# Block 7's transpose on TensorE, and three reorderings on GpSimd and VectorE, in a gated cross-attention and expert kernel

## The chip, the cores and the metric

The kernel runs on one core of a Trainium2 chip. The time is the device time of the program in microseconds; lower is better. A core has five engines that run their own instruction streams and meet at semaphores: TensorE (PE in the profile; its weight loads are PEld), VectorE (DVE), ScalarE (ACT), GpSimd (POOL) and SyncE (SP), which here issues the DMAs.

## What is computed

For each of 8 batch blocks x (256 x 1024) and ctx (256 x 1024), in float32:

```python
# attention part: t from ctx, p from layernorm(x), g from ctx
t, p, g = Wt @ ctx, Wp @ layernorm(x), Wg @ ctx
att = sum(p_group * g_group)                    # one number per group, 8 groups of 32 rows
y = Wz_group @ (att * t_group)
x = x + tanh(g_xattn) * (groupnorm(y) * gn_w + gn_b + ctx)
# expert part: 64 experts of rank 8, the best 16 weighted by a softmax
h = layernorm(x)
gate = softmax over the 16 best of (h @ Wq.T) @ keys.T
x = x + tanh(g_ffn) * 2 * ((h @ A.T) * gate) @ B.T
```

## The kernel before

A block has 2 tiles (t = 0, 1) of 128 rows and 1024 columns, in two halves of 512. To keep float32 accuracy, each operand of a product is split into a high and a low part (names ending in _hi and _lo), and a product is the sum of three: high by high, high by low, low by high.

The attention part of block n needs: the gram of x and ctx from transposed loads (`gram`, operands xT and cT), corrected for the mean of x (`gram_fix`, `M_high`, `M_low`, with x_rs = 1/deviation of x from `x_root`), `n_product`, the product u of the folded weights and ctx (`u_product`, low part of ctx from `c_low`), its statistics, group sums (`group_means`, `group_att_var`), `slopes`, and `w_tiles`, which writes the new x into uw (w_done). `w_tiles` adds what `scale_ctx` (ScalarE) and `x_add` (GpSimd) made of c_sb and x_sb: scaled ctx plus x. The expert part needs the new x transposed (hT), the A product (`z_product`), the choice of experts (`gate`, 11 small VectorE operations ending in zg), zT, and the B products (`out_product`, 4 per block), added to uw by `add_out` and stored.

Everything is written by hand, in one order per engine. The rounds b = 2 to 6 run the expert part of block b beside the attention part of block m = b + 1 and the gram of block b + 2. What the steps of the change touch:

- The transpose of the new x. For blocks 0 to 2 TensorE does it: `hT(t, n)` makes 8 transposes of 128x128 into t_ps; ScalarE's `hT_high` copies the high part, VectorE's `hT_low` takes the low part. From block 3 on (`turned_h`) the tile goes to DRAM and back in another arrangement (`write_w`, `read_w` on SP), and VectorE transposes in 32x32 squares (`hT_turn`, L856), then `hT_low`.
- GpSimd's order in round 2's neighbourhood: the low parts of xT, cT for block 3, `c_low(3)` (L388), `x_root(3)` (L409), `w_root(2)` (L417, L421: 1/deviation of the new x, from `w_square` on ScalarE, L542), then `x_add(3)` (L403) and the low parts of block 4 (L369). GpSimd works in pieces of 512 columns.
- `load_x(m + 1)` on SP waits, tile by tile, for xt_done, which `x_add(m)` signals, since there is one x_sb.
- VectorE's statistics of x: `x_row_stats` (L730, waits for the load), `x_moments` (L735, L737 x_ve, L738). In rounds 2 to 5 the row statistics of block m + 1 stand between gate(0, b) and gate(1, b), the moments further down.
- `u_product` (L1132) of block m has four uses of a w_ps bank, in the order 2, 3, 0, 1; uses 0 and 1 wait for zg of gate(1, b), since its A product lies in those banks.

Of the kernel before, what the change touches and what calls it, by code (L numbers as in the profile page):

```python
# [6 lines left out]
def flamingo_block(nc, x, ctx, xT, cT, wt, wzT, wpT, wg, aT, bT, wq, keysT, norms, out):  # L7
# [16 lines left out]
    KH = KD // 2  # L24
# [10 lines left out]
    with ExitStack() as stack:  # L35
# [138 lines left out]
        def per_tile(n, t):  # L174
            return T * n + t + 1
# [32 lines left out]

        def turned_h(n):

            return n >= 3

        def turned_z(t, n):
            return 2 <= n < NB - 1 and not (t == 1 and n == NB - 2)
# [130 lines left out]
        def _(pool):  # L345
# [38 lines left out]
            def c_low(n):  # L384
                for t in range(T):
                    pool.wait_ge(c_hi_s, per_tile(n, t))
                    for cols in pieces():
                        last = pool.tensor_tensor(c_lo[:, t, cols], c_sb[n % 2][:, t, cols],  # L388
                                                  c_hi[:, t, cols].bitcast(f32), ALU.subtract)
                    last.then_inc(c_lo_s, 1)  # L390
# [24 lines left out]
            def w_root(n):  # L415
                pool.wait_ge(w_squared, per_tile(n, T - 1))
                step(pool.tensor_tensor(w_ve[:, :], w_sq[:, :], eps[:, :], ALU.add))  # L417
                settle()
                if n > 1:
                    pool.wait_ge(zg_done, per_tile(n - 1, T - 1))  # L420
                pool.tensor_tensor(w_rs[:, :], w_ve[:, :], minus_half[:, :], ALU.pow).then_inc(w_rstd, 1)  # L421
# [28 lines left out]
            cT_low(0, 3)  # L450
            y_root(2)
            xT_low(1, 3)
            pool.wait_ge(w_done, per_tile(2, T - 1))
            cT_low(1, 3)
            c_low(3)
            x_root(3)
            w_root(2)
            for m in range(3, NB):
                x_add(m)
                if m + 1 < NB:  # L460
                    for h in range(NH):
                        xT_low(h, m + 1)
                        cT_low(h, m + 1)
                    x_root(m + 1)
                y_root(m)
                if m + 1 < NB:

                    pool.wait_ge(w_done, per_tile(m, T - 1))
                    c_low(m + 1)
                w_root(m)  # L470
# [232 lines left out]
        def _(dve):  # L703
# [292 lines left out]
            x_stats(3)  # L996
            gram_fix(3)
            M_low(3)
            minus_means(3)
            hT_low(1, 2)  # L1000
            add_out(3, 1)
            for b in range(2, NB - 1):
                m = b + 1
                gate(0, b)
                if b < NB - 2:
                    for t in range(T):
                        x_row_stats(t, m + 1)
                    gate(1, b)
                u_statistics(m, (1,))
                att_reduce(m)  # L1010
                u_statistics(m, (0,))
                group_deviation(m)
                if b < NB - 2:
                    x_moments(m + 1)
                slopes(m, lambda: zT_turn(0, b))
                w_tiles(m, (0,))
                zT_low(0, b)
                w_tiles(m, (1,))
                if b < NB - 2:
                    zT_turn(1, b)  # L1020
                    zT_low(1, b)
                    minus_means(m + 1)
                    gram_fix(m + 1)
                    M_low(m + 1)
                    add_out(0, b)
                    add_out(1, b)
                    hT_turn(0, m)
                    add_out(2, b)
                    hT_turn(1, m)
                    add_out(3, b)  # L1030
                else:
                    gate(1, b)
                    add_out(0, b)
                    zT_low(1, b)
                    add_out(1, b)
                    hT_turn(0, m)
                    add_out(2, b)
                    hT_turn(1, m)
                    add_out(3, b)
            gate(0, NB - 1)  # L1040
            zT_low(0, NB - 1)
            gate(1, NB - 1)
# [6 lines left out]
        def _(pe):  # L1049
# [261 lines left out]
            for b in range(2, NB - 1):  # L1311
                m = b + 1
                z_product(0, b)
                if b < NB - 2:
                    z_product(1, b)
                    u_product(m, {1: lambda: n_product(m)})
                    gram(m + 1, {(0, 3): lambda: group_means(m), (0, 6): lambda: group_att_var(m),
                                 (1, KH): lambda: ctx_sums(m + 1)})
                    out_product(0, b)
                    out_product(1, b)  # L1320
                    out_product(2, b)
                    out_product(3, b)
                else:
                    u_product(m, {1: lambda: n_product(m)})
                    z_product(1, b, {(1, 0): lambda: group_means(m), (KH - 1, 0): lambda: group_att_var(m)})
                    out_product(0, b)
                    out_product(1, b, {2: lambda: zT(1, b)})
                    out_product(2, b)
                    out_product(3, b)

            last_n = NB - 1
            z_product(0, last_n)
            pe.wait_ge(out_added, per_use(last_n - 1, USES - 1))
            z_product(1, last_n, {(KD - 2, 0): lambda: zT(0, last_n)})
            out_product(0, last_n)
# [58 lines left out]
```

## Time and profile before

| | us |
|---|---|
| median of 3 runs | 326.19 (325.48 to 326.62) |
| the profiled execution | 325.48 |
| its span | 323.7 |
| TensorE busy | 317.5 (98%) |
| VectorE busy | 245.7 (76%) |
| ScalarE busy | 173.6 (54%) |
| GpSimd busy | 165.9 (51%) |

The granted clock of TensorE is 1.00 in every stretch of the span, the higher of its two levels, 2.4 GHz. Busy shares are means over the whole span. The profiled execution is the fastest of the three runs; about 1.8 us of its time lie outside the span. "Idle before" names what ended an engine's idle time.

### The profile page before, as it was taken

How to read it: one execution, taken by the hardware profiler on the slowest of the kernel's cores; microseconds unless marked ns; L12 is line 12 of the kernel's file. 1: busy time of each engine (PE TensorE's matmuls, PEld its weight loads, DVE VectorE, ACT ScalarE, POOL GpSimd, SP SyncE). 2: the span in 40 equal slices, each digit the busy share in tenths (PEclk: the TensorE clock that was granted, in tenths of full speed). 3: DMA queues.
4: the chain of work that ended last, by engine and by line, in shares of the span. 5: the costliest groups of instructions: out<-in, count | busy, mean ns of one | idle time of the engine just before them, and what ended most of it. 6: DMA issues, size and time to landing. Idle time of an engine off the chain costs nothing.

```text
span 323.7 us, 5501 instructions
## 1 busy us (share of the span) xinstructions
PE 317.5 (98%) x1944; PEld 287.3 (89%) x1944; DVE 245.7 (76%) x635; ACT 173.6 (54%) x296; POOL 165.9 (51%) x156
## 2 busy tenths in 40 slices
PE   7999999999999999999999999999999999999995
PEld 6588998899988999898999899898999889989984
DVE  0777897595588836888987798887987798789362
ACT  2579845676256485286536648176555654354110
POOL 0174699199464969239581668429591580010000
PEclk9999999999999999999999999999999999999999
DMA  7999900980640595149951899228962632181102
GB/s 242 410 389 395 373 4 15 335 300 1 206 186 14 183 308 186 59 132 269 398 214 32 274 345 352 69 99 264 365 249 65 226 134 88 44 256 71 65 32 97
DMA packets 27946, 62.68 MB, mean 194 GB/s; under 512 B 2432, under 2 KB 12288, under 8 KB 27920
## 3 DMA queue, kind: packets, MB, share of 16 engines
q1 hardware_dynamic: 27568, 62.14, 54.4%
q8 instruction: 15, 0.25, 0.3%
q10 hardware_dynamic: 352, 0.20, 0.2%
q14 instruction: 11, 0.09, 0.1%
HBM read 46.34 MB, written 15.99 MB: 193 GB/s over the span
## 4 chain that ended last, share of the span: by engine, by line
PE 91%; DMA 4%; DVE 1%; SPq 1%; ACT 1%; issue 1%; ACTq 0%; DVEq 0%
PE z_ps L1213 20%; PE w_ps L1243 18%; PE w_ps L1132 12%; PE w_ps L1213 12%; PE z_ps L1083 9%; PE w_ps L1250 9%; DMA c_sb<-in_ctx 4%; PE t_ps L1160 2%; PE z_ps L1062 2%; PE w_ps L1083 2%; PE t_ps L1190 2%; DVE c_lo L936 1%; PE t_ps L1227 1%; PE z_ps L1160 1%; PE z_ps L1145 1%
## 5 line engine op out<-in xcount | busy, mean ns | idle before, releaser
L1243 PE MATMUL w_ps<-B_hi,zT_hi 128*128 128x512 f32 x128 | 50.8, 397 | 0.0
L1243 PE MATMUL w_ps<-B_lo,zT_hi 128*128 128x512 f32 x128 | 50.0, 391 | 0.0
L369 POOL TENSOR_TENSOR xT_lo<-xT_in,xT_hi 128x512 fp32r<-128x512 f32 x24 | 30.6, 1297 | 20.4 <-ACT xT_hi L481 17.6
L403 POOL TENSOR_TENSOR c_sb<-c_sb,x_sb 128x512 f32<-128x512 f32 x28 | 36.2, 1326 | 7.2 <-ACT c_sb L577 7.2
L388 POOL TENSOR_TENSOR c_lo<-c_sb,c_hi 128x512 fp32r<-128x512 f32 x24 | 30.3, 1293 | 14.3 <-DVE uw L835 14.3
L531 ACT ACTIVATE uw<-w_ps,neg_u 128x512 f32<-128x512 f32 x32 | 20.1, 684 | 28.8 <-DVE neg_u L780 28.8
L1213 PE MATMUL z_ps<-A_hi,hT_hi 128*128 128x288 f32 x160 | 34.6, 298 | 0.2 <-ACT hT_hi L548 0.2
L1250 PE MATMUL w_ps<-B_hi,zT_lo 128*128 128x512 f32 x128 | 34.3, 390 | 0.0
L1213 PE MATMUL z_ps<-A_lo,hT_hi 128*128 128x288 f32 x160 | 34.0, 294 | 0.0
L548 ACT ACTIVATE hT_hi<-t_ps 128x512 fp32r<-128x512 f32 x32 | 18.5, 598 | 28.8 <-DVE t_ps L856 22.4
L369 POOL TENSOR_TENSOR cT_lo<-cT_in,cT_hi 128x512 fp32r<-128x512 f32 x24 | 30.6, 1299 | 2.4 <-DVE uw L835 2.4
L1250 PEld LDWEIGHTS w_ps<-B_hi,zT_lo 128*128 128x128 f32 x128 | 24.0, 188 | 5.1
L1243 PEld LDWEIGHTS w_ps<-B_hi,zT_hi 128*128 128x128 f32 x128 | 24.1, 188 | 4.5
L1243 PEld LDWEIGHTS w_ps<-B_lo,zT_hi 128*128 128x128 f32 x128 | 24.1, 188 | 4.5
L914 DVE SCALAR_TENSOR_TENSOR uw<-w_ps,tg,uw 128x512 f32<-128x512 f32 x32 | 23.3, 744 | 4.9 <-PE w_ps L1250 4.6
L1213 PEld LDWEIGHTS z_ps<-A_hi,hT_hi 128*128 128x128 f32 x160 | 25.9, 188 | 1.1 <-ACT hT_hi L548 0.4
L730 DVE BATCH_NORM_STATS2 x_st<-x_sb 128x6 f32<-128x512 f32 x32 | 19.9, 679 | 8.1 <-DMA x_sb<-in_x 8.1
L1213 PEld LDWEIGHTS z_ps<-A_lo,hT_hi 128*128 128x128 f32 x160 | 25.8, 189 | 0.0
L409 POOL TENSOR_TENSOR x_rs<-x_ve,minus_half 128x2 f32<-128x2 f32 x8 | 5.6, 702 | 37.4 <-DVE x_ve L737 37.4
L1213 PE MATMUL z_ps<-A_hi,hT_lo 128*128 128x288 f32 x160 | 24.7, 297 | 0.0
L775 DVE BATCH_NORM_STATS2 u_st<-w_ps 128x6 f32<-128x512 f32 x32 | 21.2, 690 | 3.3 <-PE w_ps L1132 3.3
L1083 PE MATMUL z_ps<-cT_hi,xT_hi 128*128 128x256 f32 x80 | 23.7, 297 | 0.0
(165 smaller groups left out, 843.0 us busy)
## 6 DMA issues: line engine op xcount, KB each, us to landing
c_sb<-in_ctx SPq DMA_DIRECT2D x16, 512.0 KB, 7.6
x_sb<-in_x SPq DMA_DIRECT2D x16, 512.0 KB, 7.8
xT_in<-in_xT SPq DMA_DIRECT2D x14, 512.0 KB, 6.9
cT_in<-in_cT SPq DMA_DIRECT2D x14, 512.0 KB, 8.0
out_block<-uw SPq DMA_DIRECT2D x14, 512.0 KB, 5.6
w_through<-uw SPq DMA_DIRECT2D x10, 512.0 KB, 3.2
c_sb<-w_through SPq DMA_DIRECT2D x10, 512.0 KB, 4.2
z_through<-zg_sb SPq DMA_DIRECT2D x9, 256.0 KB, 2.3
```

The source lines that it names most:

```text
L369: last = pool.tensor_tensor(lo[:, chunks, :], came[:, chunks, :], hi[:, chunks, :].bitcast(f32), ALU.subtract)
L388: last = pool.tensor_tensor(c_lo[:, t, cols], c_sb[n % 2][:, t, cols], c_hi[:, t, cols].bitcast(f32), ALU.subtract)
L403: last = pool.tensor_tensor(c_sb[n % 2][:, t, cols], c_sb[n % 2][:, t, cols], x_sb[:, t, cols], ALU.add)
L531: act.activation(uw[n % 2][:, t, cols], w_ps[k][:, :], ACT.Identity, bias=neg_u[:, t:t + 1]).then_inc(u_copied, 1)
L730: step(dve.bn_stats(x_st[:, t, 6 * h:6 * h + 6], x_sb[:, t, h * HALF:(h + 1) * HALF]))
L775: step(dve.bn_stats(u_st[:, t, 6 * h:6 * h + 6], w_ps[k][:, :]))
L914: dve.scalar_tensor_tensor(uw[n % 2][:, t, cols], w_ps[k][:, :], tg2[:, 0:1], uw[n % 2][:, t, cols], ALU.mult, ALU.add).then_inc(out_added, 1)
L1083: last = pe.matmul(gram_bank(n, t)[:, 0:C], a[:, k, t * P:(t + 1) * P], c[:, k, :], start=(k == 0 and a is xT_hi and c is cT_hi), stop=(k ...
L1132: last = pe.matmul(w_ps[k][:, :], w[:, c, rows], v[:, c, cols], start=(c == 0 and w is Wu_hi and v is c_hi), stop=(c == T - 1 and w is Wu_lo))
L1213: last = pe.matmul(banks[i][:, 0:ZH], (hT_lo if low else hT_hi)[:, t, k * P:k * P + P], w[:, k, i * ZH:(i + 1) * ZH], start=(k == 0 and no ...
L1243: pe.matmul(w_ps[k][:, :], zT_hi[:, t, row], w[:, j, cols], start=(j == 0 and w is B_hi), stop=False)
L1250: last = pe.matmul(w_ps[k][:, :], zT_lo[:, t, j * P:(j + 1) * P], B_hi[:, j, cols], start=False, stop=(j == KN - 1))
```

## The change

- Block 7 is no longer turned through DRAM: `turned_h` is true for blocks 3 to 6 alone. SP's two writes and two reads for it go, VectorE's four transposes too. TensorE gets hT(0, 7) ahead of the last out product of block 6, and hT(1, 7) inside the A product of block 7, tile 0. VectorE takes the low part of tile 0 ahead of add_out(2, 6) and that of tile 1 behind add_out(3, 6).
- On GpSimd, cT_low(1, 3) no longer waits for w_done of block 2, and c_low(3) moves behind x_root(3) and w_root(2).
- On VectorE, minus_means(3) moves behind hT_low(1, 2) and add_out(3, 1).
- In rounds 2 to 5, the moments of x of block m + 1 move from behind group_deviation(m) to directly behind the row statistics, ahead of gate(1, b).

```diff
--- before.py
+++ after.py
@@ -208,7 +208,7 @@
 
         def turned_h(n):
 
-            return n >= 3
+            return 3 <= n < NB - 1
 
         def turned_z(t, n):
             return 2 <= n < NB - 1 and not (t == 1 and n == NB - 2)
@@ -450,11 +450,10 @@
             cT_low(0, 3)
             y_root(2)
             xT_low(1, 3)
-            pool.wait_ge(w_done, per_tile(2, T - 1))
             cT_low(1, 3)
-            c_low(3)
             x_root(3)
             w_root(2)
+            c_low(3)
             for m in range(3, NB):
                 x_add(m)
                 if m + 1 < NB:
@@ -996,22 +995,19 @@
             x_stats(3)
             gram_fix(3)
             M_low(3)
-            minus_means(3)
             hT_low(1, 2)
             add_out(3, 1)
+            minus_means(3)
             for b in range(2, NB - 1):
                 m = b + 1
                 gate(0, b)
                 if b < NB - 2:
-                    for t in range(T):
-                        x_row_stats(t, m + 1)
+                    x_stats(m + 1)
                     gate(1, b)
                 u_statistics(m, (1,))
                 att_reduce(m)
                 u_statistics(m, (0,))
                 group_deviation(m)
-                if b < NB - 2:
-                    x_moments(m + 1)
                 slopes(m, lambda: zT_turn(0, b))
                 w_tiles(m, (0,))
                 zT_low(0, b)
@@ -1033,10 +1029,10 @@
                     add_out(0, b)
                     zT_low(1, b)
                     add_out(1, b)
-                    hT_turn(0, m)
+                    hT_low(0, m)
                     add_out(2, b)
-                    hT_turn(1, m)
                     add_out(3, b)
+                    hT_low(1, m)
             gate(0, NB - 1)
             zT_low(0, NB - 1)
             gate(1, NB - 1)
@@ -1326,10 +1322,11 @@
                     out_product(0, b)
                     out_product(1, b, {2: lambda: zT(1, b)})
                     out_product(2, b)
+                    hT(0, m)
                     out_product(3, b)
 
             last_n = NB - 1
-            z_product(0, last_n)
+            z_product(0, last_n, {(KH - 1, 0): lambda: hT(1, last_n)})
             pe.wait_ge(out_added, per_use(last_n - 1, USES - 1))
             z_product(1, last_n, {(KD - 2, 0): lambda: zT(0, last_n)})
             out_product(0, last_n)
```

TensorE at the end of block 6's B products and in block 7's A product, tile 0. Before (the last product of each kind is L1250, the A product L1213):

```order
L1250 MATMUL w_ps<-B_hi,zT_lo 128x512 [waits zT_lo_s]
L1250 MATMUL w_ps<-B_hi,zT_lo 128x512 x3
L1213 MATMUL z_ps<-A_hi,hT_hi 128x288 [waits hT_hi_s]
L1213 MATMUL z_ps<-A_hi,hT_hi 128x288
...
L1213 MATMUL z_ps<-A_lo,hT_hi 128x288 x2
L1213 MATMUL z_ps<-A_hi,hT_lo 128x288 [waits hT_lo_s]
L1213 MATMUL z_ps<-A_hi,hT_lo 128x288 x7
```

And now:

```order
L1186 MATMUL t_ps<-ident,uw 128x128 [waits zT_lo_s,w_done]
L1186 MATMUL t_ps<-ident,uw 128x128 x3
L1186 MATMUL t_ps<-ident,uw 128x128 [waits va_read,w_done]
L1186 MATMUL t_ps<-ident,uw 128x128 x3
L1239 MATMUL w_ps<-B_hi,zT_hi 128x512 [waits u_copied,zT_hi_s]
...
L1209 MATMUL z_ps<-A_lo,hT_hi 128x288 x2
L1186 MATMUL t_ps<-ident,uw 128x128 [waits hT_lo_s,w_done]
L1186 MATMUL t_ps<-ident,uw 128x128 x3
L1186 MATMUL t_ps<-ident,uw 128x128 [waits hT_lo_s,w_done]
L1186 MATMUL t_ps<-ident,uw 128x128 x3
L1209 MATMUL z_ps<-A_hi,hT_lo 128x288 [waits hT_lo_s]
L1209 MATMUL z_ps<-A_hi,hT_lo 128x288 x7
```

Twice 8 transposes (t_ps from uw) stand in TensorE's row, the first ahead of the last out product, the second between the high and the low half of the A product's first part.

GpSimd between xT_low(1, 3) and x_add(3), the piece of difference:

```order
 L369 TENSOR_TENSOR xT_lo<-xT_in,xT_hi 128x512
-L369 TENSOR_TENSOR cT_lo<-cT_in,cT_hi 128x512 [waits cT_hi_s,w_done]
+L369 TENSOR_TENSOR cT_lo<-cT_in,cT_hi 128x512 [waits cT_hi_s]
 L369 TENSOR_TENSOR cT_lo<-cT_in,cT_hi 128x512
+L409 TENSOR_TENSOR x_rs<-x_ve,minus_half 128x2 [waits x_var]
+L417 TENSOR_TENSOR w_ve<-w_sq,eps 128x2 [waits w_squared]
+L421 TENSOR_TENSOR w_rs<-w_ve,minus_half 128x2 [waits zg_done,pool_step]
 L388 TENSOR_TENSOR c_lo<-c_sb,c_hi 128x512 [waits c_hi_s]
 L388 TENSOR_TENSOR c_lo<-c_sb,c_hi 128x512
 L388 TENSOR_TENSOR c_lo<-c_sb,c_hi 128x512 [waits c_hi_s]
 L388 TENSOR_TENSOR c_lo<-c_sb,c_hi 128x512
```

The four pieces of c_low(3) stood ahead of the two roots and stand behind them now, directly ahead of x_add(3).

VectorE in round 2, between gate(0, 2) and gate(1, 2) (whose first operation writes sc). Before:

```order
L904 SCALAR_TENSOR_TENSOR zg_sb<-z_ps,g_scale,eg 128x224
L730 BN_STATS x_st<-x_sb 128x6 [waits x_in0]
L730 BN_STATS x_st<-x_sb 128x6
L730 BN_STATS x_st<-x_sb 128x6 [waits x_in1]
L730 BN_STATS x_st<-x_sb 128x6
L879 TENSOR_SCALAR sc<-w_ps,w_rs 128x64 [waits z_done,w_rstd]
L881 MAX top_a<-sc 128x8 [waits dve_step]
```

And now:

```order
L903 SCALAR_TENSOR_TENSOR zg_sb<-z_ps,g_scale,eg 128x224
L729 BN_STATS x_st<-x_sb 128x6 [waits x_in0]
L729 BN_STATS x_st<-x_sb 128x6
L729 BN_STATS x_st<-x_sb 128x6 [waits x_in1]
L729 BN_STATS x_st<-x_sb 128x6
L734 BN_AGGR x_mv<-x_st 128x2 [waits dve_step]
L734 BN_AGGR x_mv<-x_st 128x2
L736 TENSOR_SCALAR x_ve<-x_mv 128x2 [waits dve_step]
L737 TENSOR_SCALAR neg_x<-x_mv 128x2
L878 TENSOR_SCALAR sc<-w_ps,w_rs 128x64 [waits z_done,w_rstd]
L880 MAX top_a<-sc 128x8 [waits dve_step]
```

The four operations of x_moments(4) came in ahead of the gate. Rounds 3 to 5 have the same.

## Rows read from the trace of the kernel before

**Rows 1.** The page's part 4: the chain that ended last, by engine.
```profile
PE 91%; DMA 4%; DVE 1%; SPq 1%; ACT 1%; issue 1%; ACTq 0%; DVEq 0%
```
**Rows 2.** Waits of TensorE: line, releaser, us in total, times, longest.
```profile
PE w_ps L1257 <- POOL ident L350: 1.6, 1, 1.6
PE z_ps L1145 <- ACT zg_sb L519: 1.0, 1, 1.0
PE z_ps L1213 <- ACT hT_hi L548: 0.2, 1, 0.2
```
**Rows 3.** Chain in order of time: start us, us, what; A products.
```profile
69.22 2.12 PE z_ps L1213 x16
71.34 0.89 PE t_ps L1190 x8
72.24 4.25 PE z_ps L1213 x32
...
153.16 6.24 PE z_ps L1213 x48
...
295.68 6.38 PE z_ps L1213 x48
```
**Rows 4.** Timeline of VectorE: start, us, line, operation, shapes, count, idle before.
```profile
18.58 2.30 DVE L936 TENSOR_TENSOR c_lo<-c_sb,c_hi 128x1024 fp32r<-128x1024 f32 x1 [1.27 <-ACT c_hi L499]
...
101.49 2.27 DVE L835 SCALAR_TENSOR_TENSOR uw<-uw,slope,c_sb 128x1024 f32<-128x1024 f32 x1
```
**Rows 5.** Timeline of TensorE's weight loads at hT(0, 2), u_product(3), u_product(4).
```profile
103.81 0.49 PEld L1190 LDWEIGHTS t_ps<-ident,uw 128*128 128x128 f32 x3
...
132.82 0.19 PEld L1132 LDWEIGHTS w_ps<-c_hi,Wu_hi 128*128 128x128 f32 x1
...
169.53 0.19 PEld L1132 LDWEIGHTS w_ps<-c_hi,Wu_hi 128*128 128x128 f32 x1
```
**Rows 6.** Timeline of GpSimd, 100 to 132 us.
```profile
100.14 2.54 POOL L369 TENSOR_TENSOR xT_lo<-xT_in,xT_hi 128x512 fp32r<-128x512 f32 x2
...
107.55 5.05 POOL L388 TENSOR_TENSOR c_lo<-c_sb,c_hi 128x512 fp32r<-128x512 f32 x4
...
113.48 0.69 POOL L421 TENSOR_TENSOR w_rs<-w_ve,minus_half 128x2 f32<-128x2 f32 x1
116.84 5.04 POOL L403 TENSOR_TENSOR c_sb<-c_sb,x_sb 128x512 f32<-128x512 f32 x4 [2.67 <-ACT c_sb L577]
```
**Rows 7.** Timeline of ScalarE, 111 to 116 us.
```profile
112.67 0.19 ACT L542 ACTIVATION_READ_ACCUMULATOR stage<-uw 128x1 f32 x1
...
115.51 1.25 ACT L577 ACTIVATE c_sb<-c_sb,beta,tg 128x1024 f32<-128x1024 f32 x1
```
**Rows 8.** Timeline of VectorE, 110 to 139 us.
```profile
110.86 0.51 DVE L737 TENSOR_SCALAR x_ve<-x_mv 128x2 f32<-128x2 f32 x1
...
125.70 2.46 DVE L730 BATCH_NORM_STATS2 x_st<-x_sb 128x6 f32<-128x512 f32 x4
129.03 0.28 DVE L879 TENSOR_SCALAR sc<-w_ps,w_rs 128x64 f32<-128x64 f32 x1 [0.87 <-PE w_ps L1213]
...
131.31 0.88 DVE L904 SCALAR_TENSOR_TENSOR zg_sb<-w_ps,g_scale,eg 128x288 f32<-128x288 f32 x2
...
138.28 0.17 DVE L737 TENSOR_SCALAR x_ve<-x_mv 128x2 f32<-128x2 f32 x1
```
**Rows 9.** Landing of the x load (block 4, second tile) issued at 121.9 us.
```profile
DMA to landing us min/median/max: 4.4/4.4/4.4
```
**Rows 10.** Landing of the ten reads of w_through, 512 KB each.
```profile
DMA to landing us min/median/max: 3.4/4.2/5.1
```
**Rows 11.** Timeline of VectorE and of GpSimd in round 3, 162 to 169 us.
```profile
165.75 0.28 DVE L879 TENSOR_SCALAR sc<-w_ps,w_rs 128x64 f32<-128x64 f32 x1 [0.71 <-PE w_ps L1213]
168.02 0.88 DVE L904 SCALAR_TENSOR_TENSOR zg_sb<-w_ps,g_scale,eg 128x288 f32<-128x288 f32 x2
...
164.00 2.55 POOL L369 TENSOR_TENSOR xT_lo<-xT_in,xT_hi 128x512 fp32r<-128x512 f32 x2
```

## The prediction

> **What bounds the kernel now.** Read the shares of the chain that ended last first: 91% of the span is TensorE [rows 1]. Then who waits on TensorE: 1.6 us for the constants at the start, 1.0 us for the first block, and nothing longer than 0.2 us after that [rows 2]. The chain in order of time is TensorE piece behind piece from 24.6 to 320.4 us. So this program is a TensorE queue with no holes. No other engine can be made faster to any effect: an edit can only add TensorE work, take TensorE work away, or push some other engine's chain so late that TensorE has to wait. I therefore price the added TensorE work, and then look for each place where a moved step eats its slack.
>
> **Part 1, block 7 is transposed on TensorE.** Two calls of hT are added, 16 transposes of 128x128. The same helper sits inside an A product for block 1 [rows 3]: 2.12 + 0.89 + 4.25 = 7.26 us for the product with 8 transposes, 6.38 us for a product without them. That is 0.88 us for 8. No product loses an instruction, and TensorE has no idle time there, so both calls lie on the path: 2 x 0.9 = **1.8 us**. What goes is two writes and two reads of DRAM and four VectorE transposes. They lie beside TensorE's work and were waited for by nobody on TensorE, so they give nothing back. The new chain needs ScalarE's and VectorE's halves of hT, about 0.6 us each, for the first call during the last out product (2.7 us long) and for the second during z_product(0, 7) after its first 2.1 us, some 4.3 us before z_product(1, 7) begins. Neither makes TensorE wait. The last VectorE add and store are the same. A page speaks against this price: the Trainium skill, "TensorE: Matmul & The Clock Gate", Part 4: PE-mode transpose, gives about 275 ns for one 128x128 transpose in a kernel; 16 of these in a row would be 4.4 us. By the row they follow each other every 0.11 us, so I keep the row.
>
> **Part 2, GpSimd in round 2.** Two things happen. cT_low(1, 3) no longer waits for w_done, so it runs from about 102.6 us, beside VectorE's two w_tiles(2). A VectorE operation with two SBUF operands and a GpSimd piece do not run together in this trace: the first w_tile took 2.27 us because GpSimd's pair of pieces ended only at 102.68 [rows 6], and c_lo at 18.58 took 2.30 us behind a GpSimd piece that had another queued behind it [rows 4]. In the second case VectorE still got its turn at the end of the first piece and finished 1.08 us after it, exactly as the w_tile did. So the first w_tile keeps its end of 103.76. This matters, since TensorE's weight load for hT(0, 2) starts at 103.81 [rows 5]: no slack there. The second w_tile now waits for one GpSimd piece and ends about 1.0 us later. Behind it on VectorE stand the adds, hT_low(0, 2) and x_stats(3). That 1.0 us runs out before gram_fix(3), whose second half waits for TensorE until 112.5 us. Price nothing.
>
> The second thing is the price. c_low(3), four pieces of 5.05 us together, now stands behind w_root(2) [rows 6]. w_root waits for the second square of block 2 on ScalarE, ready at 112.86 us because cb_copy(3) stands ahead of it there [rows 7]. Then the two steps of w_root, 0.95 us with the gap between them, of which the root is 0.69 [rows 6], give 113.8; c_low(3) ends at 118.9 in place of 112.6. scale_ctx(3) on ScalarE needs c_lo and starts at 118.95, not 115.51; x_add(3) on GpSimd follows it by 1.33 us as now and starts at 120.3, not 116.84 [rows 6, 7]. It is **3.4 us later**. Four users stand behind it. u_product(3) wants c_lo at 128.8: 10 us of slack. gram(4) wants the low parts that follow x_add on GpSimd: ready at 130.3 and 135.3, wanted at 135.7 and 137.1, so slack 1.8 us at the least. w_tiles(3) wants x_add at 140.9: ample. The fourth is the load of x for block 4, which overwrites x_sb and so is issued tile by tile as x_add ends. Its second half was issued at 121.9 and landed 4.4 us later [rows 9]; now it is issued at 120.3 + 5.1 = 125.4. The queue is then nearly empty. The nearest rows for a 512 KB read in that state are the ten reads of w_through, 3.4 to 5.1 us [rows 10], the low end for those with nothing beside them. I take 3.7: landed at 129.1.
>
> **Part 3, the moments of x ahead of the gate.** x_moments(m+1) moves ahead of gate(1, b). VectorE runs the four row statistics (2.46 us), then waits for TensorE and starts the gate at 129.03 [rows 8]. With x landed at 129.1 the last two statistics run to 130.4, and the moments follow; x_ve is reached at 130.75. x_ve is one of the operations that wait for GpSimd: it took 0.51 us at 110.86 beside a running piece and 0.17 at 138.28 with GpSimd idle [rows 8]. GpSimd runs pieces of 1.25 us without a gap from 120.3; one ends at 130.39, the next at 131.64. So the gate starts at 131.65, D = 2.6 us later than now. It frees zg, at present at 132.19 [rows 8], and u_product(3) reads that semaphore before its third use, whose weight load starts at 132.82 [rows 5]. Slack 0.63, less 0.05 for the signal: 0.58. **TensorE waits 2.6 - 0.6 = 2.0 us**. Behind zg VectorE runs u_statistics; it was 0.66 us ahead of TensorE there and is so again, so no second wait follows.
>
> In rounds 3 to 5 x lands in time and only the moments cost. Round 3: statistics end 0.71 us ahead of the gate's 165.75, so x_ve is reached at 165.42; the piece that runs ends at 166.55, so the gate starts 0.8 us late [rows 11]; zg moves from 168.90 to 169.72 against a weight load at 169.53: **0.24 us** [rows 5, 11]. Rounds 4 and 5 read the same way give the gate 0.4 us, less than the slack. Bounds of each: nothing, and one whole piece (1.25 - 0.6 = 0.65 us). The moved minus_means(3) has to come before c_low(3) is ready; it does, at 117.4 against 118.9. Nothing is gained where the moments stood, since VectorE waited there for TensorE anyway.
>
> **The sum.** 1.8 + 2.0 + 0.2 = 4.0 us. The profiled execution took 325.48 us (span 323.7), so 329.5 by it; it is the fastest of the three runs. Against the median, 326.19, the forecast is **330.2 us**, 1.2% slower.
>
> **The rivals.** (a) The load lands sooner. x_ve would catch the piece that ends at 130.39 if the read took under 3.35 us; then D = 1.4, the wait 0.8, the sum 2.9: 329.1. The trace's ten reads speak against it by a hair. The Trainium skill, "DMA: Bandwidth & Descriptors", Anatomy of one DMA — SWDGE (gpsimd) path, fits 2.0 us + bytes / 436e3 to one DMA, which is 3.2 us for 512 KB as an estimate, and by which this case would be the likeliest. Chance 0.13. (b) Round 2 has more give than I see, for instance the squares or the scaling come earlier, and only the transposes are left: +1.8, 328.0. It needs x_add(3) to start before about 118.3. Chance 0.10. (c) Another piece is missed: each chance wait for GpSimd in rounds 2 and 3 falls one piece later, +1.25 and +0.4 us: 331.8. It is decided by where the statistics end against the pieces. Chance 0.10. (d) GpSimd runs its queued pieces before VectorE gets its turn at 102.68. hT(0, 2) has no slack, so its two pieces cost TensorE 2.5 us more: 332.7. The row at 18.58 speaks against it. Chance 0.06. (e) Not slower: TensorE's own rate. Two A products took 6.24 us in round 3 where the usual is 6.38 [rows 3]; the cause isn't visible. If moving the gates put the other dozen into that state, 12 x 0.14 = 1.7 us would come back, and without the waits of round 2 the sum is +0.1: 326.3. It decides only where both hold. Chance 0.05, a tenth of it really faster.
>
> **How the numbers follow.** The forecast's own case has 0.56. About 0.3% (1 us) is what a measurement of this kernel can tell from no change; by it (a) to (d) and the forecast are slower, together 0.95, of which I take off some for (b) at +0.55% and for what I haven't seen: slower 0.92, same 0.06, faster 0.02. The range takes in (a), (b) and (c), 327.8 to 332.0, and leaves out (d), (e) and the unforeseen.
>
> **What would show it.** In the profile after: TensorE 16 instructions more, hT in the A product of block 7 at 0.9 us; in the waits of TensorE a new row of about 2 us, an L1132 product waiting for zg of VectorE near 133 us, in round 2, and a small one 37 us later; c_low(3) behind w_root(2) near 114 us; x_add(3) near 120.3; the second x load issued near 125.4; the first w_tile(2) still ending at 103.8. It is wrong if x_ve doesn't wait for GpSimd, if the 2 us hole lowers the granted clock behind it (it stayed at 1.00 behind the 1.0 us wait), or if x_add(3) starts elsewhere.

## The result, and the profile after

The changed kernel took **334.95 us** (median; 334.37 to 336.81) beside 326.06 us for the kernel before in the same runs: ratio 1.029, interval 1.025 to 1.033. (The two medians, of four executions each, divide to 1.027; over all 21 executions of the changed kernel in these runs its median is 335.85 us.) Its profiled execution took 334.46 us with a span of 332.7, which is 9.0 us more than the 323.7 of before. The forecast was 330.2 us with 332.0 as the upper end. The sign was right and the size was less than half of what came.

First the chain by engine of the kernel after, to be read against [rows 1]:

```profile
## 4 chain that ended last, share of the span: by engine, by line
PE 77%; DVE 14%; POOL 4%; DMA 2%; issue 2%; ACT 1%; DVEq 0%; ACTq 0%
```

TensorE had 91% of the chain and has 77% now. VectorE, GpSimd and a transfer are in it, so there are places now at which TensorE waits for others. Its waits (line, releaser, us in total, times, longest), against [rows 2]:

```profile
PE w_ps L1128 <- DVE zg_sb L903: 5.2, 4, 2.9
PE w_ps L1253 <- POOL ident L350: 1.6, 1, 1.6
PE z_ps L1209 <- ACT hT_hi L547: 0.2, 1, 0.2
```

The new row is four waits of u_product for the zg of VectorE, one in each of rounds 2 to 5. I measured the holes in TensorE's work from the start of the last product ahead to the start of the first behind, less the usual step of 0.12 us: 3.1, 1.0, 0.85 and 0.9 us, together **5.9 us**. The forecast had 2.0, 0.24 and nothing for the last two.

The chain in order of time (start us, us, what) goes through the first of them:

```profile
124.35 3.94 DMA x_sb<-in_x
128.29 0.02 issue
128.32 1.30 DVE x_st L729 x2
...
129.64 0.29 DVE x_mv L734 x2
...
129.95 0.04 DVE x_ve L736
129.99 0.52 issue
130.51 1.34 DVE neg_x L737
131.85 0.20 DVE sc L878
...
134.03 0.89 DVE zg_sb L903 x2
134.91 0.04 issue
134.96 4.34 PE w_ps L1128 x12
```

All times of this trace are 0.94 us earlier than those of before would be, since its start-up was that much shorter (block 0's first A product starts at 32.45 us, before at 33.38). With 0.94 added, the second x load was issued at 125.3 (forecast 125.4), it landed at 129.2 (129.1), and x_ve was done at 131.5 (131.6). Up to there the forecast's chain is right within 0.1 us. Then the row `neg_x` stands in the chain with 1.34 us, and no step of the forecast has it. It is the second line of the moments, minus the mean, 128x2 like x_ve. In VectorE's timeline of round 3 (start, us, line, operation, shapes), with GpSimd's under it, the same pair is seen:

```profile
169.23 1.11 DVE L736 TENSOR_SCALAR x_ve<-x_mv 128x2 f32<-128x2 f32 x1
170.26 1.33 DVE L737 TENSOR_SCALAR neg_x<-x_mv 128x2 f32<-128x2 f32 x1
171.51 0.27 DVE L878 TENSOR_SCALAR sc<-w_ps,w_rs 128x64 f32<-128x64 f32 x1
...
167.77 2.55 POOL L369 TENSOR_TENSOR xT_lo<-xT_in,xT_hi 128x512 fp32r<-128x512 f32 x2
170.26 2.56 POOL L369 TENSOR_TENSOR cT_lo<-cT_in,cT_hi 128x512 fp32r<-128x512 f32 x2
```

GpSimd's pieces end at about 170.3 and 171.5. x_ve was started behind 169.2 and got through at the first of these ends; neg_x came behind it, the next piece had already begun, and it got through at the second. Two operations of 0.15 us each cost 2.3 us. The groups of VectorE over the whole span (busy, mean ns of one) say it for all eight blocks; before they were 280 ns for x_ve and 304 for neg_x:

```profile
L737 DVE TENSOR_SCALAR neg_x<-x_mv 128x2 f32<-128x2 f32 x8 | 7.2, 901 | 0.0
...
L736 DVE TENSOR_SCALAR x_ve<-x_mv 128x2 f32<-128x2 f32 x8 | 4.8, 605 | 0.3
```

The trace of before had a row that shows the same, in a stretch on which the forecast did not draw. At the moments of block 1 GpSimd runs its pieces of 1.3 us without a gap (43.70 to 49.93 us), and VectorE's timeline reads:

```profile
46.89 0.62 DVE L737 TENSOR_SCALAR x_ve<-x_mv 128x2 f32<-128x2 f32 x1
47.42 1.31 DVE L738 TENSOR_SCALAR neg_x<-x_mv 128x2 f32<-128x2 f32 x1
```

The mean of 304 ns is this one row and seven of 0.15 to 0.17 us.

The second thing that the forecast left out of its sum stands behind the long wait. TensorE's timeline there:

```profile
134.96 0.50 PE L1128 MATMUL w_ps<-c_hi,Wu_hi 128*128 128x512 f32 x1 [2.93 <-DVE zg_sb L903]
135.29 0.39 PE L1128 MATMUL w_ps<-c_lo,Wu_hi 128*128 128x512 f32 x1
...
136.53 0.63 PE L1128 MATMUL w_ps<-c_hi,Wu_hi 128*128 128x512 f32 x1
136.96 0.63 PE L1128 MATMUL w_ps<-c_lo,Wu_hi 128*128 128x512 f32 x1
```

The second product follows the first by 0.33 us; after that they follow each other every 0.23 us, and every 0.43 us from 136.5 us on. The stretches (us, busy time of PE, PEld, DVE, ACT, POOL with instructions, then the granted clock) show why:

```profile
103.00:134.00 31.00, 29.03 (x205) 27.55 (x204) 21.86 (x56) 15.19 (x25) 24.51 (x21) 1.00 0.57 187
134.00:142.00 8.00, 7.04 (x34) 6.17 (x35) 5.32 (x17) 2.76 (x5) 0.93 (x2) 0.79 0.12 33
142.00:157.00 15.00, 15.00 (x85) 13.05 (x84) 12.42 (x22) 10.44 (x21) 9.39 (x10) 1.00 0.69 217
```

A mean of 0.79 over 8 us, at levels 1 and 0.5 of full speed, is 8 x 0.21 / 0.5 = 3.4 us at the lower level (1.2 GHz), some 1.5 us of work lost: the twelve products from 134.96 us on take 4.34 us here, and 2.84 us in a kernel below that keeps its clock there.

The account from the start of block 0's first A product to the start of the last product, which leaves the start-up out: 286.57 us before, 296.47 after, so +9.9. Of it 1.8 are the transposes, 5.9 the four holes and 1.5 the clock. 0.4 us stand right behind the holes: in all four rounds the second product follows the first by 0.33 to 0.34 us where 0.23 is usual. The last 0.3 are the two A products of round 3, which took 6.24 us each before and take 6.38 and 6.40 now. That isn't owed to the change: in the kernel with the transposes alone (below), which differs from that of before in nothing that runs in round 3, they take 6.38 and 6.40 too, and so they do (6.38 to 6.40) in every other profile of this case. There is one profile of the kernel before, and why they are shorter in it stays open. Every steady part below is 0.3 us further above it than its edit explains. The start-up gave back 0.9. The page's clock row shows the dip as its only digit under 9:

```profile
PEclk9999999999999999799999999999999999999999
```

### The profile page after: what moved, and what is told of

The parts are those of the page before. It is cut to its first block, busy times and chain, and to the rows that moved or that the text cites. A ratio compares the mean times of both kernels' runs of the same rounds, so it can differ in the third digit from the quotient of the medians.

```text
span 332.7 us, 5526 instructions
## 1 busy us (share of the span) xinstructions
PE 321.8 (97%) x1960; PEld 290.7 (87%) x1960; DVE 249.6 (75%) x631; ACT 173.2 (52%) x296; POOL 168.7 (51%) x156
## 4 chain that ended last, share of the span: by engine, by line
PE 77%; DVE 14%; POOL 4%; DMA 2%; issue 2%; ACT 1%; DVEq 0%; ACTq 0%
PE z_ps L1209 17%; PE w_ps L1239 17%; PE w_ps L1128 9%; PE w_ps L1246 8%; PE z_ps L1079 7%; PE z_ps L1058 4%; PE w_ps L1209 4%; DVE x_st L729 3%; PE w_ps L1106 2%; DVE zg_sb L903 2%; PE w_ps L1079 2%; DVE neg_x L737 2%; POOL c_sb L403 2%; POOL c_lo L388 2%; PE t_ps L1186 1%
## 5 line engine op out<-in xcount | busy, mean ns | idle before, releaser
L403 POOL TENSOR_TENSOR c_sb<-c_sb,x_sb 128x512 f32<-128x512 f32 x28 | 37.2, 1362 | 6.5 <-ACT c_sb L576 6.5
L413 POOL TENSOR_TENSOR y_rs<-y_ve,minus_half 128x2 f32<-128x2 f32 x8 | 5.9, 741 | 55.8 <-DVE y_ve L812 55.3
L369 POOL TENSOR_TENSOR cT_lo<-cT_in,cT_hi 128x512 fp32r<-128x512 f32 x24 | 32.5, 1378 | 0.0
L1128 PE MATMUL w_ps<-c_hi,Wu_hi 128*128 128x512 f32 x56 | 23.1, 413 | 5.2 <-DVE zg_sb L903 5.2
L841 DVE TENSOR_TENSOR hT_lo<-t_ps,hT_hi 128x512 fp32r<-128x512 f32 x32 | 21.2, 682 | 6.9 <-ACT hT_hi L547 6.2
```

Source lines behind the costliest of these rows:

```text
L369: last = pool.tensor_tensor(lo[:, chunks, :], came[:, chunks, :], hi[:, chunks, :].bitcast(f32), ALU.subtract)
L403: last = pool.tensor_tensor(c_sb[n % 2][:, t, cols], c_sb[n % 2][:, t, cols], x_sb[:, t, cols], ALU.add)
L841: dve.tensor_tensor(hT_lo[at], t_ps[g][:, :], hT_hi[at].bitcast(f32), ALU.subtract).then_inc(hT_lo_s, 1)
L1128: last = pe.matmul(w_ps[k][:, :], w[:, c, rows], v[:, c, cols], start=(c == 0 and w is Wu_hi and v is c_hi), stop=(c == T - 1 and w is Wu_lo))
```

## The experiments

Every kernel here computes the full result. "Steady part" is the stretch defined above, read from each run's profile (286.57 us before, 296.47 changed); it leaves out the start-up, which varies by up to 3.3 us from profile to profile (the first A product starts at 32.0 to 35.3 us). Ratios are to executions of the kernel before that were taken beside the run; they are those on record, and differ by up to 0.002 from the quotients of the medians shown.

The theory after the result: neg_x waits for a piece of its own in every round, which is the whole miss beside the clock. The rivals: the added GpSimd order is dearer than forecast; the transposes are; or the parts are cheap alone and only together dear.

**The transposes alone (e1_transpose).** Part 1 of the change.

```diff
-            return n >= 3
+            return 3 <= n < NB - 1
...
                     out_product(2, b)
+                    hT(0, m)
                     out_product(3, b)
```

> The kernel before with part 1 alone: block 7 transposed on TensorE, two calls of hT, SP's two writes and two reads for it gone. Theory: TensorE is full there and each call of 8 transposes costs 0.9 us, so +1.8 us on 326.1 = 327.9, hT at 0.88 us a call and no new wait of TensorE. Rival: the transposes find room or the DRAM round trip cost something unseen; then less than +0.9 us, 326.1 to 327.0.

Measured: 328.67 us, ratio 1.0056 [1.0031, 1.0082], steady part 288.65. No new wait of TensorE. In the chain (start us, us, what) the two calls stand with 0.88 and 0.89 us, as [rows 3] have it for block 1:

```profile
294.87 0.88 PE t_ps L1190 x8
...
300.63 0.89 PE t_ps L1190 x8
```

By the ratio this is +1.8 us, the forecast's term; by the medians it is +2.3, and the steady part is 2.1 longer, which is 1.8 and the 0.3 of the kernel before's own A products. The estimate of 4.4 us that the forecast worked out from the Trainium skill, "TensorE: Matmul & The Clock Gate", Part 4: PE-mode transpose, lies outside the interval (at most 1.0082, which is 2.7 us). The Trainium skill's figure of about 275 ns isn't at fault; it is how long one transpose lasts, and the trace of before has the same, 274 ns as the mean of 48 (busy us, mean ns):

```profile
L1190 PE MATMUL t_ps<-ident,uw 128*128 128x128 f32 x48 | 6.3, 274 | 0.0
```

But the next one starts long before the last one ends, so eight of them are through in 0.88 us. The estimate took the duration of one for the distance between two.

**GpSimd's order alone (e2_pool).** Part 2.

```diff
-            pool.wait_ge(w_done, per_tile(2, T - 1))
             cT_low(1, 3)
-            c_low(3)
             x_root(3)
             w_root(2)
+            c_low(3)
```

> The kernel before with the GpSimd edits alone (cT_low(1, 3) without its wait, c_low(3) behind w_root(2)). Theory: x_add(3) starts 3.4 us later, the second half of x for block 4 lands at 129.2 us of before's clock, its statistics end at 130.5 and gate(1, 2) starts there, 1.45 us late; less the slack of 0.6 TensorE waits 0.9 us: 327.0. No round after it waits. Rival: the late load alone accounts for most of round 2's wait in the changed kernel, 2.5 us or more: 328.6.

Measured: 326.79 us, ratio 1.0017 [0.9985, 1.0049]. By time this can't be told from no change. The steady part is 287.66 (+1.1, of which 0.3 are the A products again), and the trace shows one new hole, of 0.8 us, in round 2:

```profile
PE w_ps L1131 <- DVE zg_sb L903: 0.6, 1, 0.6
```

**The moments alone (e3_moments).** The part of the diff that puts x_moments ahead of gate(1, b).

```diff
-                    for t in range(T):
-                        x_row_stats(t, m + 1)
+                    x_stats(m + 1)
                     gate(1, b)
...
                 group_deviation(m)
-                if b < NB - 2:
-                    x_moments(m + 1)
```

> The kernel before with x_moments(m+1) ahead of gate(1, b) in rounds 2 to 5, nothing else. Theory after the result: x_ve and neg_x each wait for a GpSimd piece of their own, so the gate is 1.6 to 2.1 us late in each round and TensorE waits about 1.0 us in each of four: +4.0 us, 330.1. Rival, as the prediction had it: only x_ve waits, +0.0 to +0.4 us, 326.1 to 326.5.

Measured: 328.81 us, ratio 1.0094 [1.0056, 1.0132], steady part 291.06, so +4.5: 3.7 are the four holes, 0.4 the slower step behind each, 0.3 the A products. The four waits are there with the x load of before, at its old time; the granted clock stays at 1.00 behind all of them.

```profile
PE w_ps L1129 <- DVE zg_sb L904: 3.0, 4, 0.9
```

VectorE's timeline in round 2 of this kernel:

```profile
127.33 0.91 DVE L737 TENSOR_SCALAR x_ve<-x_mv 128x2 f32<-128x2 f32 x1
128.16 1.33 DVE L738 TENSOR_SCALAR neg_x<-x_mv 128x2 f32<-128x2 f32 x1
129.40 0.28 DVE L879 TENSOR_SCALAR sc<-w_ps,w_rs 128x64 f32<-128x64 f32 x1
```

So part 3, which I had priced at 0.24 us outside round 2, is the dearest of the three by itself.

**The changed kernel with neg_x at its old place (e4_neg_late).** x_ve stays ahead of the gate, only the second line of the moments goes back.

```diff
+            def neg_means():
+                step(dve.tensor_scalar(neg_x[:, :], x_mv[:, :, 0], -1.0, None, ALU.mult))
...
-                    x_stats(m + 1)
+                    x_stats(m + 1, False)
...
                 group_deviation(m)
+                if b < NB - 2:
+                    neg_means()
```

> The changed kernel, but of the moments only neg_x is taken back to its old place behind group_deviation(m) in rounds 2 to 5; x_ve stays ahead of the gate. Theory: the waits of rounds 3 to 5 (1.04, 0.85, 0.91 us) shrink to 0.3 us or nothing, that of round 2 from 3.1 to 1.9 us. If a hole of 1.9 us leaves the granted clock at 1.00 the sum is the prediction's, +4.0 us, 330.1; if it lowers it as behind the 3.1 us hole, +5.5 us, 331.6. Rival: the delay isn't neg_x's own but follows from x_ve's place, so nothing changes: 335.

Measured: 329.99 us, ratio 1.0101 [1.0060, 1.0141], steady part 290.35. This one line took 6.1 us off the steady part. The holes of rounds 3 to 5 are gone, that of round 2 is 1.8 us, and the clock is 1.00 behind it:

```profile
PE w_ps L1134 <- DVE zg_sb L907: 1.7, 1, 1.7
...
134.00:142.00 8.00, 6.97 (x47) 6.46 (x48) 6.34 (x25) 4.00 (x7) 2.43 (x4) 1.00 0.12 35
```

It is the kernel that the forecast described (2.0 us in round 2, 330.2 us): the missing term was neg_x, and the clock went with it.

**The changed kernel with both lines of the moments one column at a time (e5_columns).** Same values, each 128x2 operation as two of 128x1.

```diff
-                dve.tensor_scalar(x_ve[:, :], x_mv[:, :, 1], EPS, None, ALU.add).then_inc(x_var, 1)
-                step(dve.tensor_scalar(neg_x[:, :], x_mv[:, :, 0], -1.0, None, ALU.mult))
+                for t in range(T):
+                    last = dve.tensor_scalar(x_ve[:, t:t + 1], x_mv[:, t, 1:2], EPS, None, ALU.add)
+                last.then_inc(x_var, 1)
+                for t in range(T):
+                    step(dve.tensor_scalar(neg_x[:, t:t + 1], x_mv[:, t, 0:1], -1.0, None, ALU.mult))
```

> The changed kernel with x_ve and neg_x each written as two operations on one column (128x1) in place of one on 128x2. In the traces a VectorE operation from SBUF to SBUF on 128x1 took 0.15 us beside a running GpSimd piece (neg_max at 123.22, 129.62), while x_ve and neg_x on 128x2 waited. Theory: it is the 128x2 form that waits for GpSimd; with it gone TensorE's waits in rounds 3 to 5 go (from 1.04, 0.85, 0.91 us to under 0.2), round 2 keeps about 1.3 us for the late load, and the granted clock stays at 1.00: 1.8 + 1.3 = +3.1 us on 326.3, 329.4. Rival: any such operation waits, and four of them wait longer than two: 336 or more.

Measured: 330.77 us (before 327.20 beside it), ratio 1.0114 [1.0060, 1.0169], steady part 290.44. The holes of rounds 3 to 5 are gone; one of 1.5 us is left in round 2, and the clock is 1.00 behind it:

```profile
PE w_ps L1131 <- DVE zg_sb L906: 1.3, 1, 1.3
```

VectorE's timeline in round 2, with GpSimd's under it:

```profile
132.24 0.21 DVE L737 TENSOR_SCALAR x_ve<-x_mv 128x1 f32<-128x1 f32 x2
132.37 0.20 DVE L740 TENSOR_SCALAR neg_x<-x_mv 128x1 f32<-128x1 f32 x2
132.49 0.27 DVE L881 TENSOR_SCALAR sc<-w_ps,w_rs 128x64 f32<-128x64 f32 x1
...
131.62 2.55 POOL L369 TENSOR_TENSOR xT_lo<-xT_in,xT_hi 128x512 fp32r<-128x512 f32 x2
```

A piece runs from 131.6 to 132.9, and all four one-column operations go through beside it, between 132.24 and 132.57 us. Twice as many instructions, and nothing waits. This tells the wait apart from VectorE's own duration and from anything in the data: same data, same place, another width. The Trainium skill, "SBUF — State Buffer", Who interferes with whom, has the rule: tensor_scalar from SBUF to SBUF can enter a mode that uses two ports, and whoever of it and a GpSimd instruction comes first keeps the shared pair for its whole length, while the other is blocked. The Trainium skill, "VectorE: DVE Perf Modes", Mode 2×_2P, asks of source and destination that their outermost dimension of more than one be even, or odd and equal in both. With two columns it is even, and the trace agrees: neg_x took 1.34 us at two columns in the profile after. One column has no dimension of more than one, and there the rows decide: its two operations took 0.20 us together and waited for nothing. The rows also have what the forecast lacked: each instruction waits anew, so the second of two pays again.

**The changed kernel without the moved moments (e7_no_moments).** Parts 1 and 2 together, moments at their old place.

```diff
-                    x_stats(m + 1)
+                    for t in range(T):
+                        x_row_stats(t, m + 1)
                     gate(1, b)
...
                 group_deviation(m)
+                if b < NB - 2:
+                    x_moments(m + 1)
```

> The changed kernel with the moments of x at their old place (parts 1, 2 and minus_means alone). If the parts add up it takes part 1's 1.8 us and the late load's wait of 0.8 us: 326.3 + 2.6 = 328.9, no wait of TensorE in rounds 3 to 5. Rival: the parts help or hinder each other elsewhere, and it lies over 1 us off.

Measured: 329.22 us, ratio 1.0064 [1.0039, 1.0089], steady part 289.47 (+2.9), one hole of 0.8 us. Parts 1 and 2 just add up: 1.8, 0.8 and the 0.3 of before's A products. Parts 2 and 3 don't: in round 2 they cost 0.8 us each alone and 3.1 together. The slacks explain it. Behind the gate there are 0.58 us until zg is wanted, and ahead of it VectorE stood idle for 0.87 us [rows 8]. The late load alone costs L - 0.58 = 0.8, so L is 1.4. The moments alone cost M - 0.87 - 0.58 = 0.84, so M is 2.3, which is what x_mv, x_ve and neg_x take in the rows. Together L + M - 0.58 = 3.1: the late load has used up the idle time in which the moments lay, and the slack counts once.

**The hole filled (e6_filled, then e9_changed_again and e10_filled_again side by side).** The changed kernel with 22 products ahead of u_product(3), whose result is overwritten before anyone reads it; they run while TensorE would wait.

```diff
+                        if n == 3 and k == 0:
+                            pe.wait_ge(zg_done, per_tile(2, 0))
+                            for _ in range(22):
+                                pe.matmul(z_ps[0][:, 0:ZH], Wu_hi[:, 0, 0:P], A_hi[:, 0, 0:ZH], start=True, stop=True)
                         pe.wait_ge(zg_done, per_tile(n - 1, T - 1))
```

> The changed kernel with 22 products added on TensorE in round 2, in the hole of 3.1 us ahead of u_product(3)'s third use; their result is overwritten by the gram that follows, and nothing waits for them but the queue. They last 22 x 0.132 = 2.9 us. Theory: the clock fell behind the hole because TensorE stood still, which cost 1.5 us; filled, the hole is as long but the products behind it run at their usual pace, 0.228 us for 512 columns and not 0.427: 1.5 us faster than the changed kernel, 333.4. Rival: the clock falls for another reason, at 136.5 us or elsewhere, and the time stays at 334.9.

Measured: 335.30 us, ratio 1.0238 [1.0199, 1.0278], steady part 294.84, no wait and no slow products in round 2. As this was one profile, and the profile after is from another series of runs, I ran both side by side.

> The changed kernel once more, on the same chip and beside the same runs of before as the filled one, since the time outside the steady part differs by up to 1.5 us from profile to profile (the granted clock falls near 26 us in some). Theory: 2.9% slower than before again, the granted clock low for 3.4 us behind the 3.1 us hole of round 2. Rival: the low clock there was chance and is absent this time, and the time lies 1.5 us lower.

> The changed kernel with the hole of round 2 filled by 22 products, once more, beside the changed kernel. Theory: 1.6 us faster than the changed kernel beside it (its steady part, from the first A product to the last product, took 294.84 us against 296.47), the granted clock at 1.00 through round 2. Rival: within 0.5 us of it, and the clock falls in round 2 or later all the same.

Measured: the changed kernel 334.94 us, ratio 1.0243 [1.0210, 1.0276]; filled 334.47 us, ratio 1.0230 [1.0198, 1.0261]. The stretch from 134 to 142 us, first of the changed kernel, then of the filled one:

```profile
134.00:142.00 8.00, 5.06 (x19) 4.00 (x18) 6.43 (x24) 1.58 (x3) 3.69 (x4) 0.79 0.11 33
```

```profile
134.00:142.00 8.00, 7.99 (x54) 7.27 (x53) 7.39 (x27) 1.62 (x4) 3.79 (x4) 1.00 0.11 33
```

u_product(3) starts at 137.72 us in the one and at 137.76 in the other, so it waits for the same thing. Behind it the clock is down in the one and not in the other, and the twelve products of its first part are through, at 140.60 us, in the filled kernel while in the changed one the eighth starts at 140.87. That TensorE stands still is what lowers the clock there, since nothing else was changed. By the medians, filling gives 0.5 us, which these intervals can't tell from nothing. The steady parts, 295.46 and 294.82, don't compare directly, because the profile of the changed kernel had no hole in round 5 (neg_x took 0.15 us there) and the filled one had, 0.85 us; with that the clock's part is 0.6 + 0.9 = 1.5 us. The mean clocks listed for each execution say the same without any timeline. One stretch of 3.4 us at half speed is 0.5% of the span, so a mean of 0.995 is one such stretch and 0.990 two. Of 27 executions of the changed kernel 17 are near 0.990 (median 336.0 us), 10 near 0.995 (334.4) and none above. Of 10 of the filled kernel none is near 0.990, 8 are near 0.995 (335.3) and 2 near 1.0 (333.4). So the filled kernel has one stretch less. What the stretch costs a whole execution comes out smaller this way: 1.0 us between the executions with the fewest stretches of either kernel (334.4 and 333.4), 0.7 between the next (336.0 and 335.3), where the products of the profiles show 1.5 and this run's expectation had 1.6. Why it is less stays open.

**The other way round (e8_turn_1_2 and e11_turn_again).** If 8 transposes on TensorE cost 0.9 us, one call of hT fewer than before should gain. From the kernel before: the second tile of block 2's h is turned through DRAM and VectorE, as those of blocks 3 and on are.

```diff
-            out_product(3, 1, {2: lambda: hT(1, 2)})
+            out_product(3, 1)
...
-            hT_low(1, 2)
             add_out(3, 1)
+            hT_turn(1, 2)
...
-            load_c(4)
+            load_c(4, (0,))
+            write_w(1, 2)
             store(1, 0)
+            read_w(1, 2)
```

> The kernel before, with one more tile taken off TensorE instead of two put onto it: block 2's second tile goes through DRAM and VectorE transposes it behind add_out(3, 1), in VectorE's idle 5.4 us before gate(0, 2); hT_high(1, 2) stands behind scale_ctx(3), and the load of that half of ctx for block 4 waits for it. Theory: 8 transposes less on TensorE, 0.9 us, and no new wait, since hT_lo(1, 2) is ready by 121.5 us and wanted at 121.6 or later: 326.3 - 0.9 = 325.4. Rival: the turned tile comes too late for z_product(1, 2), TensorE waits as much as it saves or more: 326.3 to 327.5.

> The kernel before with block 2's second tile turned by VectorE, once more, for a narrower interval. Theory: 0.9 us less on TensorE, less 0.2 us that z_product(0, 2) now waits, so 0.7 us faster than before (0.2%). Rival: no difference.

Measured: 326.27 us beside 327.20, ratio 0.9977 [0.9953, 1.0001], and again 326.29 beside 327.12, ratio 0.9982 [0.9955, 1.0009]. The steady part is 0.3 us shorter in both (286.25 and 286.29), not 0.9. Laid product by product beside the trace of before, the queue is 0.9 us ahead behind the transposes that went. It loses 0.3 at the A product behind them, whose weight load now waits for VectorE:

```profile
115.25 0.30 PEld L1216 LDWEIGHTS z_ps<-A_hi,hT_hi 128*128 128x128 f32 x2 [0.46 <-DVE M_lo L768]
```

It loses another 0.3 in round 3, where the kernel before had its two short A products, which isn't owed to this edit. So the edit itself is worth some 0.6 us on TensorE.

It is the fastest version that I have, by 0.2%, and both intervals touch no change, so I don't claim it as a gain.

## Why the prediction was wrong, point by point

- **Part 1, transposes 1.8 us:** right, +1.8 us alone, 0.88 and 0.89 us a call. The forecast was right to keep to the row [rows 3], but it had no measure against it to fear: the 275 ns of the Trainium skill, "TensorE: Matmul & The Clock Gate", Part 4: PE-mode transpose, are the duration of one transpose, which the trace has at 274, and transposes that overlap take less than their durations together.
- **First w_tile keeps its end, so hT(0, 2) has no wait:** right. VectorE's pair of w_tiles took 4.50 us with GpSimd's pieces in turn between them, and no weight load waited there. Rival (d) is out.
- **c_low(3) behind w_root(2), x_add(3) 3.4 us later, load issued at 125.4, landed after 3.7:** right within 0.1 us for the issue; the landing took 3.9. Rival (a) is out, since it needed under 3.35. Its 3.2 us were an estimate from a fit that the Trainium skill, "DMA: Bandwidth & Descriptors", Anatomy of one DMA — SWDGE (gpsimd) path, has for DMAs that GpSimd issues; SyncE issues this load. Rival (b) is out, since x_add(3) started at 120.2. Rival (e) is out too: round 3's A products took 6.38 and 6.40 in the changed kernel, and the other A products did not get shorter.
- **Round 2, D = 2.6 us: the step that failed.** The forecast put the wait for GpSimd on x_ve, "one of the operations that wait", and let neg_x go free. I had read neg_x at 0.15 us at 111.28 in the trace of before, right behind the x_ve of [rows 8] that had waited, and took one row for the rule, though the same trace has it at 1.31 at 47.42, behind an x_ve that had waited 0.62. It took 1.34. D was 2.6 + 1.1 = 3.7, the hole 3.1 in place of 2.0. With this one line moved back it is 1.8.
- **Rounds 3 to 5, 0.24 us and nothing: the same step.** The bound "one whole piece" for a round was too low, as two instructions can each lose one: x_ve 1.11 and neg_x 1.33 us in round 3. Measured 1.0, 0.85 and 0.9. That is 2.5 us, more than round 2's share of the miss.
- **The clock: named as what would make it wrong, priced at nothing.** The 1.0 us wait from which I argued was no bound for a longer one. In rounds 2 to 5 the clock stayed at 1.00 behind holes of up to 1.8 us and was down for 3.4 us behind both profiled ones of 3.1 us. +1.5 us. It hangs on the failed step: with neg_x moved back and a hole of 1.8 us it stays away.
- **Rival (c), "another piece is missed",** came nearest, with one piece more in rounds 2 and 3 (+1.25 and +0.4 us) and 331.8 us. But it gave that piece to an x_ve that comes too late for the piece before. x_ve came in time and was done at 131.5 us as forecast; the piece was lost by neg_x, in all four rounds.

The profiled execution is 9.0 us above that of before where the forecast had 4.0. Of these 5.0 us neg_x is 1.1 in round 2 and 2.5 in the others, the clock 1.5, the slower step behind each hole 0.4 and the A products that were short in the profile of before 0.3, which is 5.8, and the shorter start-up took back 0.9. The range was too narrow because its upper end took one uncertain wait per round and no price for the clock.

## What to carry to other kernels

When an operation moves to a place where another engine holds a shared resource, price every instruction of it, not the first: each one queues anew, and two of 0.15 us cost up to 2.3 us here. Look for such a pair in the whole trace, not only near the place that it moves to: the row at 47.42 us had the price. Where a small operation must stand ahead of a critical one, look whether its other shape stays out of the quarrel, here 128x1 in place of 128x2. Slack is spent once, so parts that cost 0.8 us each alone cost 3.1 together; and the hole of 3.1 us cost 1.5 more behind itself through the clock, where one of 1.8 us cost nothing there.

## What I had not expected of the hardware

- With the whole moments ahead of the gate, five profiles with four rounds each, neg_x behind an x_ve that had waited lost a whole GpSimd piece (1.32 to 1.34 us) in 19 of 20 cases; once, at 248.94 us in the repeated changed kernel, it took 0.15. At the moments of block 1 it took 1.31 us in the kernel before (47.42 us), and 1.31 to 1.32 in every other profile with two columns. Near 111 us, where the moments of block 3 stand, it went through at once in the kernel before (111.28 us) and in the one with the transposes alone (112.91), and lost 1.34 us in the one with the moments alone (110.10) and in both of the kernel with the turned tile (111.26 and 113.24), each time behind an x_ve of 0.51 us. What lets it through now and then stays open.
- The lower clock doesn't begin at one fixed place behind the hole of round 2. In the profile after the products were slow from 136.5 us on, 1.5 us behind the end of the hole; in the repeated changed kernel from the first one on (137.72 us).
- The clock is down for 3.4 us from 24.4 to 25.5 us on in some profiles, that is, during the start-up, and the mean clocks show such a stretch in some executions of every kernel; it makes much of the spread of the times. What brings it is open: TensorE stood idle for 0.96 us ahead of 24.57 us in the kernel before, where the clock stayed at 1.00, and not at all there in the one with neg_x late, where it fell at 24.35 us. Of the executions of the kernel before that were taken beside the experiments, those with a mean clock of 0.993 to 0.995 took 327.1 to 327.4 us (medians, 37 in all), those at 0.998 to 1.0 took 325.4 to 325.8 (20). By these groups the stretch is worth about 1.6 us; whether a kernel can avoid it wasn't tried.
